# Pairs of PSUM banks, one opening load and a new order of the work, with no dummy matmuls in the attention

**Profile.** One profiled execution on the slowest core, in us unless ns is written; L12 is line 12 of the kernel. 1 busy time (PEld: TensorE's weight loads), 2 busy tenths in 40 slices (PEclk: granted clock), 3 DMA queues, 4 the chain that ended last, 5 costly groups with the idle time before them and its releaser, 6 DMA issues.

```text
span 129.1 us, 3202 instructions; the slowest of 8 cores (122.8 to 129.1 us)
## 1 busy us (share of the span) xinstructions
PE 107.6 (83%) x1112; PEld 75.6 (59%) x1112; DVE 69.6 (54%) x169; ACT 49.5 (38%) x104; POOL 22.5 (17%) x38
## 2 busy tenths in 40 slices
PE   5649878798599999999599735999479999999970
PEld 5527545576389567887366435578237675655530
DVE  0007697977935206667902562476983648870540
ACT  4003287846452209830530421075063623336200
POOL 7930664803600000020000030011000030000000
PEclk9999999999855699999999996579999999999999
DMA  1999999999200000000000000000000000010001
GB/s 35 255 242 293 309 328 334 317 339 348 117 5 0 0 5 0 5 3 5 0 3 0 5 0 0 0 0 5 0 0 0 0 10 0 0 60 0 3 8 62
DMA packets 2035, 9.99 MB, mean 77 GB/s; under 512 B 224, under 2 KB 608, under 8 KB 1760
## 3 DMA queue, kind: packets, MB, share of 16 engines
q1 hardware_dynamic: 2016, 9.75, 24.0%
HBM read 9.37 MB, written 0.39 MB: 76 GB/s over the span
## 4 chain that ended last, share of the span: by engine, by line
PE 72%; issue 8%; DVE 7%; DMA 5%; ACT 5%; DVEq 0%; SPq 0%; ACTq 0%
PE bank L821 11%; PE bank L1014 9%; PE bank L858 9%; PE bank L989 8%; PE bank L805 8%; DMA c_first<-in_first 5%; PE bank L784 3%; PE bank L970 2%; ACT HT L406 2%; PE bank L898 2%; PE bank L1001 2%; PE bank L918 2%; PE bank L881 2%; PE bank L954 2%; PE bank L934 2%
## 5 line engine op out<-in xcount | busy, mean ns | idle before, releaser
L406 ACT ACTIVATE HT<-bank,c_first 128x368 f32<-128x368 f32 x32 | 16.1, 568 | 12.4 <-PE bank L805 12.3
L821 PE MATMUL bank<-HT,XB 128*64 128x56 f32 (+1 forms) x448 | 17.8, 234 | 1.8 <-issue 1.5
L821 PEld LDWEIGHTS bank<-HT,XB 128*64 128x64 f32 x448 | 15.9, 148 | 4.9 <-issue 4.1
L368 POOL TENSOR_TENSOR ry<-var,minus_half 94x4 f32<-94x4 f32 x4 | 4.0, 1008 | 66.7 <-DVE var L591 66.7
L989 PE MATMUL bank<-Z,c_experts 128*128 128x376 f32 x36 | 13.7, 486 | 1.9 <-DVE Z L644 1.3
L1014 PE MATMUL bank<-mixed,c_experts 128*128 128x376 f32 x36 | 13.6, 481 | 0.0
L487 ACT ACTIVATE hidden<-bank,c_mats 128x376 f32<-128x376 f32 x16 | 9.2, 572 | 10.5 <-PE bank L989 8.3
L747 DVE TENSOR_TENSOR mixed<-hidden,bank 128x376 f32<-128x376 f32 x16 | 8.5, 541 | 7.0 <-ACT hidden L487 3.6
L538 DVE TENSOR_TENSOR VT<-bank,WY 128x368 f32<-128x368 f32 x16 | 8.5, 539 | 6.2 <-PE bank L821 5.7
L858 PE MATMUL bank<-VT,c_mats 128*128 128x368 f32 x32 | 11.8, 526 | 0.0
L989 PEld LDWEIGHTS bank<-Z,c_experts 128*128 128x128 f32 x36 | 6.5, 189 | 6.6 <-issue 4.3
(11 more groups left out here) (126 smaller groups left out, 160.6 us busy)
## 6 DMA issues: line engine op xcount, KB each, us to landing
XB<-in_banded SPq DMA_DIRECT2D x4, 896.0 KB, 12.6
XT<-in_turned SPq DMA_DIRECT2D x4, 736.0 KB, 7.8
c_experts<-in_experts SPq DMA_DIRECT2D x1, 1152.0 KB, 18.3
c_mats<-in_mats SPq DMA_DIRECT2D x1, 1065.0 KB, 11.9
out<-h SPq DMA_DIRECT2D x2, 188.0 KB, 2.3
c_place<-in_place SPq DMA_DIRECT2D x1, 271.5 KB, 7.6
c_first<-in_first SPq DMA_DIRECT2D x1, 130.0 KB, 6.6
```

The source lines that it names most:

```text
L406: act.activation(HT[z % 2][:, 2 * i:2 * i + 2, :], src, ACT.Abs, bias=cs["row_neg"]).then_inc(bc_read, 1)
L821: mm = pe.matmul(dst, XB[z][:, b, j, :], HT[z % 2][:, KP * h:KP * h + KP, W * b + w0:W * b + w1], start=True, stop=True, skip_group_check= ...
```

**Timings so far.**

| quantity | value |
|---|---|
| time, median of 3 runs | 132.32 us (131.41 to 132.98) |
| the profiled execution: its own time | 131.02 us |
| its span, the slowest of 8 cores | 129.1 us |
| spans of the 8 cores | 122.8 to 129.1 us |
| granted TensorE clock, mean by core | 0.919 to 0.972 |
| TensorE busy | 107.6 us, 83% of the span |
| VectorE, ScalarE busy | 69.6 us, 49.5 us |
| TensorE's share of the chain that ended last | 72% |
| all DMA | 9.99 MB |

**Task.**

```python
# x: (128, 750, 64); K = 16 taps, W = 46 windows, S = 47 tokens, D = 128
off = einsum('bwkc,ock->bow', xr, w_off) + b_off              # offsets, 32 per window
dy, dx = off[:, 0::2], off[:, 1::2]
px = base + dx;  x0 = floor(px);  frac = px - x0              # where each tap reads
v0, v1 = gather(xt, x0), gather(xt, x0 + 1)                   # 0 outside the sequence
val = max(0, 1 - |dy|) * ((1 - frac) * v0 + frac * v1)
tok = concat(cls, einsum('bckw,dck->bwd', val, w_def) + b_def) + pe
n = layernorm(tok);  Q, K, V = n @ Wq.T, n @ Wk.T, n @ Wv.T
hid = tanh(W1q @ Q (per query) + W1k @ K (per key) + b1)      # 16 wide, per pair
h = tok + softmax(Q K' / sqrt(D) + W2 @ hid + b2) @ V
n = layernorm(h);  scores = softmax(n @ gate_w.T)             # 8 experts, the top 2 weighted
out = h + sum_e share_e * (relu(n @ w1[e] + b1[e]) @ w2[e] + b2[e]) + relu(n @ sw1 + sb1) @ sw2 + sb2
```

**Change tried.** Four things change together. `px` now fills a pair of PSUM banks with four matmuls and ScalarE reads the pair in one instruction of 736 columns, so a quad has 6 readings, through two pairs; VectorE's first copy of `pos_sel` and `wy_sel` is shared with ScalarE. The constants needed at the start and the first quad's input are one array, loaded in two halves, and the loads behind it come in another order. The order of steps of every engine is new: among others `tok1` now stands behind `est0.1`, and the number and places of dummy matmuls ahead of `setup` are others (24 in all, where 14 were). No `warm` step stands behind `setup`. The banks of `dense`, `conv` and the flag move to make room.

```diff
 PXB = KP
-BCN = PXB + KP // 2
+XG = K // 4
+BCN = XG + KP // 4
 HATS = K // 4 + 1
 EPS = 1e-5
 ZEROED = 7 + 4 * UNITS
 KQ = -(-S // (4 * KG)) * KG
 KH = 2 * KQ
 
+OPENING = [("wof", KP * 32), ("boff", 1), ("less_hi", 1), ("less_mid", 1), ("row_neg", 1), ("tapsel", 2 * K), ("selm", 128),
+           ("rowbase", W), ("rowband", W)]
+OPEN = sum(n for _name, n in OPENING)
 PACKS = {
-    "first": [("wof", KP * 32), ("boff", 1), ("less_hi", 1), ("less_mid", 1), ("row_neg", 1)],
-    "place": [("selm", 128), ("rowbase", QT), ("rowband", QT), ("tapsel", 2 * K), ("sharesel", E), ("row_all", BANDS)],
     "mats": [("ident", RT), ("fold", S), ("own_half", 2 * H), ("wdef", KP * D), ("bdef", 1), ("cls", 1), ("peT", S),
              ("center", 128), ("wq", 128), ("wk", 128), ("wvT", 128), ("w1qT", H), ("w1kT", H), ("b1h", 1), ("gwT", E), ("tri", E * E), ("fb1", 9),
-             ("b2col", 1), ("sb2", 1), ("w2blk", KG * 32), ("b2rows", D)],
+             ("b2col", 1), ("sb2", 1), ("w2blk", KG * 32), ("b2rows", D),
+             ("sharesel", E), ("row_all", BANDS)],
     "experts": [("w1e", 9 * 128), ("w2e", 9 * 128)],
 }
 
 
 ORDER = {
     "tensor": (
-        "warm8 conv0 warm2 place0 warm2 conv1 warm2 place1 px0.0 px0.1 px0.2 px0.3 px0.4 conv2 px0.5 px0.6 px0.7 place2 px0.8 "
-        "px0.9 px0.10 px0.11 dense0.0 px1.0 px1.1 dense0.1 px1.2 px1.3 px1.4 px1.5 px1.6 conv3 px1.7 dense0.2 px1.8 "
-        "dense0.3 px1.9 px1.10 place3 px1.11 dense1.0 px2.0 px2.1 dense1.1 px2.2 px2.3 px2.4 px2.5 px2.6 dense1.2 px2.7 px2.8 "
-        "dense1.3 setup px2.9 px2.10 px2.11 tok0 px3.0 px3.1 px3.2 dense2.0 px3.3 cena0 px3.4 dense2.1 px3.5 px3.6 "
-        "dense2.2 px3.7 px3.8 vara0 px3.9 dense2.3 px3.10 px3.11 dense3.0 hid0 dense3.1 dense3.2 hsc0 spra0 dense3.3 ypart0 "
-        "flg sco0 tok1 est0.0 val0 est0.1 cena1 vara1 hid1 turn0 av0 hsc1 spra1 cenb0 ypart1 varb0 sco1 gate0 est1.0 val1 "
-        "est1.1 sprb0 up0.0 up0.1 up0.2 down0.0 turn1 up0.3 bias0 av1 cb0.0 up0.4 cb0.1 up0.5 cenb1 cb0.2 cb0.3 down0.1 up0.6 "
-        "varb1 gate1 down0.2 cb0.4 up0.7 down0.3 cb0.5 up0.8 down0.4 cb0.6 down0.5 sprb1 cb0.7 down0.6 down0.7 up1.0 up1.1 "
-        "down0.8 up1.2 up1.3 cb1.0 cb1.1 cb1.2 down1.0 up1.4 up1.5 cb1.3 cb1.4 bias1 up1.6 up1.7 down1.1 up1.8 cb1.5 down1.2 "
-        "cb1.6 down1.3 down1.4 cb1.7 down1.5 down1.6 down1.7 down1.8 "
+        "warm1 warm5 warm11 conv0 warm3 place0 warm1 warm1 conv1 place1 px0.0 px0.1 warm2 px0.2 px0.3 px0.4 conv2 px0.5 px1.0 "
+        "dense0.0 dense0.1 place2 px1.1 px1.2 dense0.2 px1.3 conv3 px1.4 px1.5 dense0.3 px2.0 px2.1 place3 setup px2.2 px2.3 "
+        "dense1.0 dense1.1 px2.4 dense1.2 dense1.3 px2.5 px3.0 tok0 px3.1 px3.2 cena0 dense2.0 vara0 dense2.1 hid0 dense2.2 "
+        "px3.3 hsc0 spra0 px3.4 dense2.3 px3.5 ypart0 dense3.0 dense3.1 sco0 est0.0 dense3.2 dense3.3 est0.1 tok1 val0 cena1 "
+        "turn0 vara1 av0 hid1 cenb0 hsc1 spra1 varb0 gate0 ypart1 sco1 est1.0 sprb0 est1.1 up0.0 up0.1 flg val1 up0.2 up0.3 "
+        "down0.0 up0.4 turn1 up0.5 cb0.0 cb0.1 cb0.2 av1 cb0.3 cb0.4 bias0 up0.6 cenb1 down0.1 up0.7 gate1 cb0.5 varb1 down0.2 "
+        "down0.3 up0.8 cb0.6 down0.4 down0.5 sprb1 cb0.7 down0.6 down0.7 up1.0 up1.1 down0.8 up1.2 cb1.0 cb1.1 up1.3 up1.4 "
+        "down1.0 cb1.2 up1.5 up1.6 down1.1 cb1.3 up1.7 cb1.4 cb1.5 cb1.6 bias1 down1.2 down1.3 up1.8 down1.4 down1.5 cb1.7 "
+        "down1.6 down1.7 down1.8 "
     ),
...
     "vector": (
...
-        "far sums0.1 flg tok1 estc0.0 estc0.1 shift0.0 shift0.1 shift0.2 vara1 probs0.0 probs0.1 probs0.2 "
-        "rstda1 resid0 hqs1 norma1 sums1.0 sums1.1 varb0 rank0.0 rank0.1 rank0.2 estc1.0 rank0.3 rank0.4 "
...
+        "hat3.2 vt2.2 norma0 hat3.3 hqs0 vt2.3 sums0.0 hat3.4 vt3.0 sums0.1 vt3.1 estc0.0 vt3.2 vt3.3 estc0.1 shift0.0 shift0.1 "
+        "shift0.2 probs0.0 probs0.1 tok1 probs0.2 vara1 resid0 rstda1 hqs1 sums1.0 norma1 rank0.0 far varb0 rank0.1 rank0.2 "
...
+    "sync": (
+        "turned1 bands0 turned2 turned3 load0 bands1 bands3 load1 bands2 "
+    ),
 }
...
-        bank = [ctx.enter_context(nc.psum_tensor(f"bank{i}", [128, 512], fp32)) for i in range(8)]
-        BCB, DNB, OFFB, SUMB = (0, 1, 2), (3, 4), 5, 5
+        pair = [ctx.enter_context(nc.psum_tensor(f"pair{i}", [128, 1024], fp32)) for i in range(4)]
+        bank = [pair[i // 2][:, 512 * (i % 2):512 * (i % 2) + 512] for i in range(8)]
+        BCB, DNB, OFFB, SUMB = (0, 1, 2), (4, 5), 7, 5
...
             def load_turned(z):
                 wait(sp, conv_full, z - 1)
-                sp.dma_start(XT[z % 2][:, :, :], turned[z]).then_inc(xt_in[z], 16)
+                sp.dma_start(xt_room[z % 2], turned[z - 1]).then_inc(xt_in[z], 16)
 
             def load_bands(z):
                 sp.dma_start(XB[z][:, :, :, :].rearrange("p b j c -> p (b j c)"), banded[z]).then_inc(xb_in[z], 16)
 
-            def load_mats():
-                sp.dma_start(packs["mats"], consts["mats"]).then_inc(mats_in, 16)
-
-            def load_experts():
-                sp.dma_start(packs["experts"], consts["experts"]).then_inc(experts_in, 16)
-
-            load_turned(0)
-            sp.dma_start(packs["first"], consts["first"]).then_inc(first_in, 16)
-            sp.dma_start(packs["place"], consts["place"]).then_inc(place_in, 16)
-            load_turned(1)
-            load_bands(0)
-            load_turned(2)
-            load_bands(1)
-            load_turned(3)
-            load_mats()
-            load_bands(2)
-            load_bands(3)
-            load_experts()
+            def load_pack(i):
+                pack, arrived = (("mats", mats_in), ("experts", experts_in))[i]
+                sp.dma_start(packs[pack], consts[pack]).then_inc(arrived, 16)
+
+            half = OPEN + KP * QT // 2
+            sp.dma_start(opening_room[:, 0:half], opening[:, 0:half]).then_inc(opening_in, 16)
+            sp.dma_start(opening_room[:, half:], opening[:, half:]).then_inc(rest_in, 16)
+            stages = {"turned": load_turned, "bands": load_bands, "load": load_pack}
+            run(ORDER["sync"], stages)
...
-            act.wait_ge(first_in, 16)
+            act.wait_ge(opening_in, 16)
+            act.activation(pos_sel[:, K // 2:K, :], cs["tapsel"][:, K // 2:K].unsqueeze(2).broadcast_to([128, K // 2, 128]),
+                           ACT.Copy).then_inc(wy_sel_ready, 1)
+            act.activation(wy_sel[:, :, :].rearrange("p q (h c) -> p (q h) c", h=2),
+                           cs["tapsel"][:, K:2 * K].unsqueeze(2).broadcast_to([128, K, C]), ACT.Copy).then_inc(wy_sel_ready, 1)
...
                 act.wait_ge(bc_full, n + 1)
-                src = bank[BCB[n % 3]][:, 0:2 * QT].rearrange("p (t n) -> p t n", t=2)
-                if i < PXB:
+                src = pair[n % 2][:, :].rearrange("p (k c) -> p k c", k=2)[:, :, 0:2 * QT]
+                if i < XG:
                     if i == 0:
                         wait(act, dense_full, QB * (z - 1))
-                    act.activation(HT[z % 2][:, 2 * i:2 * i + 2, :], src, ACT.Abs, bias=cs["row_neg"]).then_inc(bc_read, 1)
+                    dst = HT[z % 2][:, 4 * i:4 * i + 4, :].rearrange("p (k t) n -> p k (t n)", k=2)
+                    act.activation(dst, src, ACT.Abs, bias=cs["row_neg"]).then_inc(bc_read, 1)
                 else:
-                    q = 2 * (i - PXB)
-                    act.activation(WY[z][:, q:q + 2, :], src, ACT.Abs).then_inc(bc_read, 1)
+                    q = 4 * (i - XG)
+                    dst = WY[z][:, q:q + 4, :].rearrange("p (k t) n -> p k (t n)", k=2)
+                    act.activation(dst, src, ACT.Abs).then_inc(bc_read, 1)
 
             def general(u):
...
-            dve.wait_ge(place_in, 16)
-            dve.tensor_copy(pos_sel[:, :, :], cs["tapsel"][:, 0:K].unsqueeze(2).broadcast_to([128, K, 128])).then_inc(
+            dve.wait_ge(opening_in, 16)
+            dve.tensor_copy(pos_sel[:, 0:K // 2, :], cs["tapsel"][:, 0:K // 2].unsqueeze(2).broadcast_to([128, K // 2, 128])).then_inc(
                 pos_sel_ready, 1)
-            dve.tensor_copy(wy_sel[:, :, :].rearrange("p q (h c) -> p (q h) c", h=2),
-                            cs["tapsel"][:, K:2 * K].unsqueeze(2).broadcast_to([128, K, C])).then_inc(wy_sel_ready, 1)
-            dve.wait_ge(first_in, 16)
 
...
             def hat(z, i):
 
-                dve.wait_ge(bc_read, BCN * z + 2 * i + 2 if i < HATS - 1 else BCN * (z + 1))
+                dve.wait_ge(bc_read, BCN * z + i + 1 if i < HATS - 1 else BCN * (z + 1))
                 t = HT[z % 2][:, 4 * i:4 * i + 4, :] if i < HATS - 1 else WY[z][:, :, :]
                 dve.tensor_scalar(t, t, 1.0, 0.0, ALU.subtract, ALU.min).then_inc(hat_ready, 1)
 
...
             def conv(z):
 
-                pe.wait_ge(first_in, 16)
                 pe.wait_ge(xt_in[z], 16)
                 offset_bank_free()
                 gone["conv"] += 1
                 for r in range(2):
+                    if r and z == 0:
+                        pe.wait_ge(rest_in, 16)
```

(91 more changed lines are left out.)

**After the run.** The edit saved 9.1% of the run time.

| | before | after |
|---|---|---|
| time, median | 132.18 us (131.41 to 132.98, 4 runs) | 120.13 us (119.33 to 121.16, 4 runs) |
| ratio, with its 95% interval | 1 | 0.909 (0.901 to 0.916) |
| the profiled execution: time, span of the slowest core | 131.02 us, 129.1 us | 119.33 us, 117.6 us |
| spans of the 8 cores | 122.8 to 129.1 us | 113.5 to 117.6 us |
| TensorE busy, median of the 8 cores' pages | 103.5 us | 101.9 us |

The last two rows already say where: TensorE does nearly the same work in nearly the same busy time, and stands idle 8.7 us less.

What follows compares the result with a forecast made beforehand. TensorE's order of work was taken to bound the kernel, so what counts is how early unit 1's experts begin: 132.3 - 1.0 - 1.5 - 3.5 + 1.0 = 127.3 us, range 123.0 to 131.5.

Steps and rivals of the forecast that it cites:

- The token projection moved behind the hidden-layer sums: Around unit 0's softmax: tok1 behind est0.1 fills TensorE's 2.5 and 0.9 us idle waits and part of the slow stretch; 3.5 us gained.
- The opening load: At the start: conv0 waits 3.2 us for 866 KB; the opening half is only 624 KB; 1.0 us gained.
- The readings in pairs: At px: half as many ScalarE readings, for which TensorE waits 1.5 us, with some handshakes between; 1.5 us gained.
- A loss of 1.0 us in unit 1's attention: Without tok1 or dummies there, short matmuls wait on VectorE and ScalarE, a low clock is likely; 1.0 us net lost.
- a low clock reaching into unit 0's experts: Half clock from unit 1's attention on: 8 us of matmuls take some 6 us longer, ending near 135 us.

**Why the direction was right and the size wrong.**

The main cause of the 12.1 us is the order around unit 0's softmax. The chain of VectorE and ScalarE steps from the last hidden-layer matmuls to the probabilities takes 5.4 us in the old order, with little for TensorE to do beside it; now TensorE does unit 1's token projection (5.2 us) meanwhile. With that stretch of the order alone put back, in an otherwise changed kernel, the time is 128.7 us instead of 120.1: 8.6 us of the 12.1. Of that, 6.4 us is the stretch itself, by the medians of the cores, and most of the rest is slow matmuls behind it.

- **The token projection moved behind the hidden-layer sums: forecast 3.5 us, and this is the term that was mis-sized.** The mechanism was right. The prediction read it off the two waits that TensorE showed, 2.5 and 0.9 us, and added almost nothing. With the stretch put back the whole cost appeared: TensorE was not busy 18.8 us instead of 13.1 (median of the cores), and its busy time was 105.9 us instead of 101.9 for the same matmuls, as the clock behind the idle stretch was 0.61 to 0.67 on all cores, and 0.74 to 0.93 without it. Two things were overlooked in the list of steps: not only the projection moved, but unit 0's scores and first hidden-layer sums were pulled ahead of the last two dense steps, so that the chain could begin as soon as those ended; and a removed idle stretch also gives back the slow matmuls behind it. The stretch from the last dense step to unit 0's transposed probabilities shrank from 16.6 to 7.8 us; with the order put back it was 14.2. The other 2.4 us come from two more steps that left it, a matmul ahead of the scores (0.9 us) and the flag, for which TensorE had waited 1.3 us; the prediction has no term for them. The projection moved alone in the kernel before, with the steps that hang on it, brought 3.9 us, close to what was forecast (by the interval, 1.6 to 5.5 us).
- **The dummies ahead of the first broadcast of positions: this term was missing.** The prediction mentioned dummies only where they are absent. There were 14 and are 24, and with the old number and places the changed kernel took 124.1 us, 4.0 us more. TensorE's matmuls begin at half clock: the first dummies take 421 ns each, later ones 275. With the 24 all eight cores change to the full clock at 4.3 to 7.7 us and keep it until 25 us at least; with the 14, four cores stay at half until 11.1 to 14.1 us, and the other four get the full clock at 4.7 to 5.9 us and lose it again by 9.3 us. The Trainium skill, "TensorE: Matmul & The Clock Gate", section "Part 1: The HAM clock gate", says that "the default state is throttled, and activity releases the throttle". The traces agree, by the dummies' 421 and 275 ns. The kernel before began so too, its slowest core at half until 13.8 us; the clock row of the profile's page prints 9 there, as the trace holds no record of the clock yet. The clock explains less than half of the 4.0 us, at most some 1.8. The rest, some 2.2 us, goes with waits of TensorE for its own instructions (the last section), which grew from 0.8 to 3.0 us as a median; why they are longer with 14 dummies was not tested.
- **The opening load: forecast 1.0 us.** It was priced from a wait of 3.2 us for the load on the slowest core; on four other cores that wait was 1.0 to 1.2 us. The positions are first broadcast 1.2 us earlier than in the kernel before. Loading in the old sequence made that 0.6 us later, and the old dummies 1.0 us, so the gain isn't the load's alone. In time the old sequence cost 0.8 us, which lies within the spread of the changed kernel's own runs (119.3 to 121.2 us). Nothing contradicts the term, and its size isn't settled.
- **The readings in pairs: forecast 1.5 us.** Read in halves again, the kernel took 121.2 us, 1.0 us more, with overlapping runs. ScalarE saves 0.29 us a pair (1.17 against 0.88 us), but it idles 8.4 us there waiting for TensorE, so little of it reaches the end. The kernel before also used three single banks in turn; they were not put back. The part of the change that gave it its name is a small part of the gain.
- **A loss of 1.0 us in unit 1's attention.** The low clock did come there, as forecast: 0.53 in 70 to 80 us on the slowest core, where the short matmuls stand one by one. Four cores had a short low stretch and spans of 113.5 to 113.7 us; two had a longer one, with spans of 117.2 and 117.6 us, so it costs the slowest core some 4 us. But the kernel before had such a stretch too. From unit 0's probabilities to its first expert it took 14.9 to 15.5 us on the cores before; after, it took 13.6 us on four cores, 14.7 on two and 17 on the two with the long stretch. So the slowest core does lose some 2 us there, and the median core nothing. Nine dummies there raised the clock of all cores to 0.969 to 0.999, and the same part took 12.6 to 14.4 us; the time of 117.6 us can't be told from a gain that was there already, as the kernel before also ran faster beside it, 130.6 us (ratios to it of 0.905, and 0.909 without the nine).

The parts don't add: 8.6, 4.0, 1.0 and 0.8 make 14.4 us. Each was measured by undoing one, and each undoing also changes where the clock falls. The strongest way to be slower that the prediction named, a low clock reaching into unit 0's experts, did not come: on the two cores with the long stretch the clock is full again at 79.4 us, 0.3 to 0.5 us before the experts begin. With the old order put back it did come on the slowest core, where the first four records of the experts took 2.88 us, and the next four, at full clock, 1.43. By that, 8 us of such matmuls would take some 8 us longer; the prediction had priced them at 6.

**What to carry to other kernels.**

Where one engine holds the end and a chain of other engines stands alone beside it, an idle stretch is worth more than its waits: count the work that could be moved into it, and the slow matmuls behind it, from the clock of the next windows. Read a new order for everything that moved, not just for the step that stands out. And dummy matmuls ahead of the real work are a term of the sum: price them from all cores, since the slowest core sets the time and the cores differ, and read the clock of the first microseconds from the durations of like matmuls, as the clock row of the profile's page prints 9 where the trace has no record yet.

**What was not expected of the hardware.**

VectorE's first copy of the selectors, 1,024 columns a partition, took 2.75 us on one core and 0.69 on another. On core 2 and on core 5 of the kernel after (start us, length us; first GpSimd's memset, then VectorE's copy):

```profile
4.84 2.65 POOL L346 MEMSET TH<- 128x3072 f32 x1
5.29 2.75 DVE L509 CAST pos_sel<-opening 128x1024 bf16<-128x1024 f32 x1 [5.29 <-DMA opening<-in_opening]
```

```profile
4.84 2.65 POOL L346 MEMSET TH<- 128x3072 f32 x1
7.71 0.69 DVE L509 CAST pos_sel<-opening 128x1024 bf16<-128x1024 f32 x1 [7.71 <-DMA opening<-in_opening]
```

The copy that began during the memset ended at 8.04 us, 0.55 us after the memset did. On all five cores where the copy began during the memset, at 5.29 to 6.79 us, it ended at 8.03 or 8.04 us; ScalarE's copy of the same size took 1.05 and 1.06 us on the two cores. The Trainium skill, "SBUF — State Buffer", section "SBUF: two separate sides", says that VectorE, in its modes that use two ports, and GpSimd share a pair of ports as an exclusive lock, and that the one that comes second is blocked for the whole instruction of the first. These rows agree, by the common end at 8.04 us. It cost nothing here, as VectorE's next step waited for the first place step anyway.

The other surprise is the wait within dense for which the profile names nothing: 0.6 to 2.3 us a core in the kernel before, 0 to 2.1 after, 1.6 to 3.9 with the old dummies. It falls while the loads still run, and the traces say what it is. Counted in matmul records from the start, of which a dummy has two, it stands at the same places on every core: ahead of the 200th or the 318th in the kernel after, and of the 202nd or the 319th with ten dummies fewer, though the work there is some 20 matmuls further on. So it belongs to a place in TensorE's list of instructions, and not to a step. And the DMA traffic holds packets of 16 KB on a queue of their own, called instruction. On core 0 of the changed kernel with the old dummies such a packet was through at 25.85 us, and dense went on at 27.14 us:

```profile
27.14 0.24 PE L822 MATMUL pair<-HT,XB 128*64 128x32 f32 x1 [2.96 <-issue]
```

In the eight kernels of this document there are 76 such waits of 0.2 us or more, and each ends 1.0 to 1.6 us after such a packet. By that, TensorE waits there for its own instructions.
